# Box angles reduced by five fused VectorE steps during the first cross attention, with the distances moved there

### What is the reference?

```python
def box_relational_embedding(boxes):            # boxes (B, N, 4)
    x_min, y_min, x_max, y_max = jnp.split(boxes, 4, axis=-1)
    cx, cy = (x_min + x_max) * 0.5, (y_min + y_max) * 0.5
    w, h = x_max - x_min + 1.0, y_max - y_min + 1.0
    delta_x = jnp.log(jnp.clip(jnp.abs((cx - jnp.swapaxes(cx, 1, 2)) / w), 0.001, None))
    delta_y = jnp.log(jnp.clip(jnp.abs((cy - jnp.swapaxes(cy, 1, 2)) / h), 0.001, None))
    delta_w = jnp.log(w / jnp.swapaxes(w, 1, 2))
    delta_h = jnp.log(h / jnp.swapaxes(h, 1, 2))
    mul = 100.0 * jnp.stack([delta_x, delta_y, delta_w, delta_h], axis=-1)
    return jnp.concatenate([jnp.sin(mul), jnp.cos(mul)], axis=-1)
```

### What does the change do?

GpSimd's seven angle steps a pair become five on VectorE (product and sum fused in one instruction). Both absolute values become a mask of the sign bit. Distances, floors, logarithms and differences move from slots 0 to 3 to slots 3 to 5, the angles to slots 5 and 6, the bounds to slot 7; sines and cosines stay. The scratch in the experts' weights is gone, and with it the wait of their load for the angles.

```diff
@@ -8,6 +8,8 @@
 F32 = mybir.dt.float32
 BF16 = mybir.dt.bfloat16
 F32R = mybir.dt.float32r
+I32 = mybir.dt.int32
+NO_SIGN = 0x7FFFFFFF
 ALU = mybir.AluOpType
 ACT = mybir.ActivationFunctionType
 AX = mybir.AxisListType
@@ -34,9 +36,10 @@
 ANGLE_MAX = 3.1415925
 
 
-DISTANCE_AT, FLOOR_AT, LOG_AT = ((0, 1), (0, 3)), ((0, 3), (1, 1)), (3, 1)
-DIFFERENCE_AT, ANGLE_AT = ((3, 2), (3, 3)), (((3, 3), (4, 0)), ((4, 2), (5, 0)))
-BOUND_AT, SINE_AT, COSINE_AT = ((5, 0), (6, 0)), (7, 3), (8, 0)
+DISTANCE_AT, FLOOR_AT, LOG_AT = ((3, 2), (3, 3)), ((4, 1), (4, 2)), (4, 3)
+DIFFERENCE_AT = ((5, 0), (5, 1))
+ANGLE_AT = (((5, 2), (5, 3), (6, 0)), ((6, 1), (6, 2), (6, 3)))
+BOUND_AT, SINE_AT, COSINE_AT = ((7, 0), (7, 1)), (7, 3), (8, 0)
 
 
 
@@ -197,9 +200,9 @@
     PB = NB // 2
     K = 64
     W = NJ * S
-    ANGLE_STEPS = 7 * PB
-
-    def __init__(self, core, emb, scratch):
+    ANGLE_STEPS = 5 * PB
+
+    def __init__(self, core, emb):
         NJ, PB, W = self.NJ, self.PB, self.W
         self.core, self.dram, self.emb = core, core.dram, emb
         used = 0
@@ -217,7 +220,8 @@
         self.quarter_turn = core.quarter_turn
 
         self.sines, self.cosines = self.pos, core.lev_mem[:, PB * W:2 * PB * W]
-        self.turns, self.off = scratch[:, 0:PB * W], scratch[:, PB * W:2 * PB * W]
+
+        self.turns = self.cosines[:, (PB - 1) * W:PB * W]
         self.s_in = core.sem("geo_boxes_loaded")
         self.s_pre = core.sem("geo_prepared")
         self.s_inv = core.sem("geo_sizes_inverted")
@@ -280,34 +284,12 @@
             pool.wait_ge(self.s_dist, 2 * q + 1)
             pool.tensor_tensor(t, t, self.grid(self.size, q, 0, K), ALU.mult).then_inc(self.s_dist, 1)
 
-        def angle(q, part):
-
-
-            t, m, off, n = self.pair(pos, q), self.pair(self.turns, q), self.pair(self.off, q), 7 * q
-            if part == 0:
-                pool.wait_ge(self.s_log, 2)
-                pool.wait_ge(self.s_diff, q + 1)
-                pool.tensor_scalar(t, t, 100.0, 0.0, ALU.mult, ALU.add).then_inc(self.s_ang, 1)
-                pool.wait_ge(self.s_ang, n + 1)
-                pool.tensor_scalar(m, t, float(1 / (2 * np.pi)), MAGIC, ALU.mult, ALU.add).then_inc(self.s_ang, 1)
-                pool.wait_ge(self.s_ang, n + 2)
-                pool.tensor_scalar(m, m, 1.0, -MAGIC, ALU.mult, ALU.add).then_inc(self.s_ang, 1)
-            else:
-                for step, turn in enumerate((TWO_PI_HI, TWO_PI_LO)):
-                    pool.wait_ge(self.s_ang, n + 3 + 2 * step)
-                    pool.tensor_scalar(off, m, -turn, 0.0, ALU.mult, ALU.add).then_inc(self.s_ang, 1)
-                    pool.wait_ge(self.s_ang, n + 4 + 2 * step)
-                    pool.tensor_tensor(t, t, off, ALU.add).then_inc(self.s_ang, 1)
-
         def quarter(k, g):
             if (k, g) == (-1, 0):
                 prepare()
             for q in range(self.PB):
                 if (k, g) == DISTANCE_AT[q]:
                     distance(q)
-                for part in range(2):
-                    if (k, g) == ANGLE_AT[q][part]:
-                        angle(q, part)
         return quarter
 
     def vector(self, v):
@@ -317,8 +299,7 @@
 
             t = self.pair(pos, q)[0:K]
             v.wait_ge(self.s_dist, 2 * q + 2)
-            v.scalar_tensor_tensor(out=t, in0=t, scalar=-1.0, in1=t, op0=ALU.mult, op1=ALU.max)\
-                .then_inc(self.s_floor, 1)
+            v.tensor_scalar(t.bitcast(I32), t.bitcast(I32), NO_SIGN, None, ALU.bitwise_and).then_inc(self.s_floor, 1)
             v.wait_ge(self.s_floor, 2 * q + 1)
             v.tensor_scalar(t, t, 0.001, None, ALU.max).then_inc(self.s_floor, 1)
 
@@ -327,14 +308,34 @@
             v.tensor_tensor(self.by_pairs(pos, q, K, 128), self.grid(self.lo, q, K, 128),
                             self.columns(self.lo_j, q, K, 128), ALU.subtract).then_inc(self.s_diff, 1)
 
+        def angle(q, part):
+
+            t, m, n = self.pair(pos, q), self.turns, 5 * q
+            if part == 0:
+                v.wait_ge(self.s_log, 2)
+                v.wait_ge(self.s_diff, q + 1)
+                v.tensor_scalar(t, t, 100.0, None, ALU.mult).then_inc(self.s_ang, 1)
+                v.wait_ge(self.s_ang, n + 1)
+                v.tensor_scalar(m, t, float(1 / (2 * np.pi)), MAGIC, ALU.mult, ALU.add).then_inc(self.s_ang, 1)
+            elif part == 1:
+                v.wait_ge(self.s_ang, n + 2)
+                v.tensor_scalar(m, m, MAGIC, None, ALU.subtract).then_inc(self.s_ang, 1)
+                v.wait_ge(self.s_ang, n + 3)
+                v.scalar_tensor_tensor(out=t, in0=m, scalar=-TWO_PI_HI, in1=t, op0=ALU.mult, op1=ALU.add)\
+                    .then_inc(self.s_ang, 1)
+            else:
+                v.wait_ge(self.s_ang, n + 4)
+                v.scalar_tensor_tensor(out=t, in0=m, scalar=-TWO_PI_LO, in1=t, op0=ALU.mult, op1=ALU.add)\
+                    .then_inc(self.s_ang, 1)
+
         def bound(q):
 
             t = self.pair(pos, q)
-            v.wait_ge(self.s_ang, self.ANGLE_STEPS // self.PB * (q + 1))
+            v.wait_ge(self.s_ang, self.ANGLE_STEPS)
             v.tensor_scalar(t, t, ANGLE_MAX, -ANGLE_MAX, ALU.min, ALU.max).then_inc(self.s_abs, 1)
             v.wait_ge(self.s_abs, 2 * q + 1)
-            v.scalar_tensor_tensor(out=self.pair(self.cosines, q), in0=t, scalar=-1.0, in1=t, op0=ALU.mult,
-                                   op1=ALU.max).then_inc(self.s_abs, 1)
+            v.tensor_scalar(self.pair(self.cosines, q).bitcast(I32), t.bitcast(I32), NO_SIGN, None, ALU.bitwise_and)\
+                .then_inc(self.s_abs, 1)
 
         def quarter(k, g):
             if (k, g) == (-1, 3):
@@ -345,6 +346,8 @@
                     floor(q)
                 elif (k, g) == DIFFERENCE_AT[q]:
                     difference(q)
+                elif (k, g) in ANGLE_AT[q]:
+                    angle(q, ANGLE_AT[q].index((k, g)))
                 elif (k, g) == BOUND_AT[q]:
                     bound(q)
         return quarter
@@ -2260,7 +2263,7 @@
             rope = rope_phase(core, st, experts.hid[:, :, :, :].rearrange("p a c n -> p (a c n)"))
         experts0 = experts.layer(0, cross0.tail, 0)
         levels = levels_phase(core, stack, lambda b: (experts.s_xn, b // HB + 1))
-        geometry = Geometry(core, emb, experts.w2[:, :, :, :].rearrange("p e c n -> p (e c n)"))
+        geometry = Geometry(core, emb)
         cross1 = cross_phase(core, stack, 1, lambda b: (levels.tail.xn_ready, b - NB + 1),
                              lambda b: (levels.tail.x_moved, b - NB + 1), "f1_router", emb,
                              experts.hid[:, 0, :, :].rearrange("p c n -> p (c n)"),
@@ -2286,8 +2289,6 @@
                 experts.load_b2(sp, 0)
                 experts.load_w1(sp, 0, 2)
                 experts.load_w1(sp, 0, 3)
-
-                sp.wait_ge(geometry.s_ang, geometry.ANGLE_STEPS)
                 experts.load_w2(sp, 0)
                 experts.load_w1(sp, 1, 0)
                 experts.load_w1(sp, 1, 1)
```

### What did one profiled run look like?

The page is one execution under the profiler, slowest core; times in us unless marked ns, Lnnn a source line. Parts: engine busy times, 40 slices in busy tenths (PEclk is TensorE's granted clock), DMA queues, the critical chain, the costliest instruction groups (busy, mean ns, idle before and its releaser), DMA issues.

```text
span 440.8 us, 9367 instructions; the slowest of 8 cores (434.9 to 440.8 us)
## 1 busy us (share of the span) xinstructions
PE 394.3 (89%) x3691; PEld 347.4 (79%) x3691; DVE 279.2 (63%) x748; ACT 201.8 (46%) x423; POOL 93.3 (21%) x124
## 2 busy tenths in 40 slices
PE   6598979999997998898787989899999999999995
PEld 2244657979877988897677978888999898998994
DVE  4899775896563437648386799744655557623734
ACT  1167765353349446557025244433343324544451
POOL 2701178920000004321103543202000000000000
PEclk9979979999999999999596995979999999999999
DMA  7900110081004780000071300001010000000000
GB/s 185 280 6 3 48 49 1 1 220 70 0 2 190 204 239 18 1 3 1 1 196 46 99 17 36 0 2 48 1 49 1 0 1 3 1 0 1 13 2 12
DMA packets 20795, 22.63 MB, mean 51 GB/s; under 512 B 3216, under 2 KB 15760, under 8 KB 20752
## 3 DMA queue, kind: packets, MB, share of 16 engines
q1 hardware_dynamic: 20752, 22.03, 17.1%
HBM read 19.66 MB, written 2.36 MB: 50 GB/s over the span
## 4 chain that ended last, share of the span: by engine, by line
PE 68%; DVE 19%; issue 6%; ACT 4%; DMA 1%; POOL 0%; SPq 0%; POOLq 0%; DVEq 0%; ACTq 0%
PE bank L1508 13%; PE bank L961 7%; PE bank L940 6%; PE bank L1006 4%; PE bank L981 4%; PE bank L1495 3%; PE bank L1496 3%; PE bank L1029 3%; PE bank L1497 3%; PE bank L1886 3%; PE bank L1867 2%; PE bank L994 2%; DVE rope_top L685 2%; DVE levels_probsT L2112 2%; DVE rope_shifted L689 1%
## 5 line engine op out<-in xcount | busy, mean ns | idle before, releaser
L1508 PE MATMUL bank<-experts_w,experts_hidden 128*128 128x128 f32 x512 | 65.7, 284 | 4.5 <-DVE experts_acc L1648 4.5
L1508 PEld LDWEIGHTS bank<-experts_w,experts_hidden 128*128 128x128 f32 x512 | 62.9, 200 | 5.0 <-issue 5.0
L1557 ACT ACTIVATE experts_hidden<-bank,experts_b 128x256 f32<-128x256 f32 x128 | 50.2, 476 | 27.4 <-PE bank L1497 26.8
L1648 DVE SCALAR_TENSOR_TENSOR experts_acc<-bank,experts_gates,experts_acc 128x128 f32<-128x128 f32 x64 | 19.5, 347 | 61.1 <-PE bank L1508 60.1
L1495 PE MATMUL bank<-experts_x_high,experts_w_high 128*128 128x256 f32 x128 | 38.4, 300 | 2.9 <-ACT experts_hidden L1557 2.8
L1264 ACT ACTIVATE probsT_mem<-bank 128x512 f32<-128x512 f32 x32 | 19.1, 596 | 47.3 <-PE bank L994 47.1
L961 PE MATMUL bank<-kT_mem,qT_mem 64*128 64x128 f32 x256 | 38.6, 293 | 0.0
L961 PEld LDWEIGHTS bank<-kT_mem,qT_mem 64*128 64x128 f32 x256 | 32.3, 195 | 7.1 <-issue 5.8
L1272 ACT ACTIVATE probs_mem<-shifted_mem 128x512 f32<-128x512 f32 x32 | 20.1, 628 | 38.6 <-DVE shifted_mem L1153 36.6
L1149 DVE TENSOR_REDUCE cross_top<-bank 128x4 f32<-128x512 f32 x32 | 22.0, 688 | 23.1 <-PE bank L961 23.0
L1496 PE MATMUL bank<-experts_x_low,experts_w_high 128*128 128x256 f32 x128 | 35.7, 279 | 0.0
(11 more groups left out here) (247 smaller groups left out, 844.7 us busy)
## 6 DMA issues: line engine op xcount, KB each, us to landing
experts_w<-in_f_w SPq DMA_DIRECT2D x8, 512.0 KB, 5.7
experts_w<-in_f_w SPq DMA_DIRECT2D x16, 256.0 KB, 5.5
box_features<-lev_mem SPq DMA_DIRECT2D x2, 1024.0 KB, 4.5
cross_feats<-box_features SPq DMA_DIRECT2D x16, 128.0 KB, 3.3
att_wq<-in_x_wq SPq DMA_DIRECT2D x2, 512.0 KB, 7.2
att_wk<-in_x_wk SPq DMA_DIRECT2D x2, 512.0 KB, 8.3
att_wo<-in_x_wo SPq DMA_DIRECT2D x2, 512.0 KB, 10.3
experts_b<-in_f_b SPq DMA_DIRECT2D x2, 512.0 KB, 7.7
```

Source lines behind the costliest of these rows:

```text
L1508: mm = pe.matmul(y_half(i)[:, t * D:(t + 1) * D], self.hid[:, i % 2, c, t * S:(t + 1) * S], self.w2[:, e, c, :], start=(c == 0), stop=(c = ...
L1557: act.activation(self.hid[:, i % 2, c, :], hidden_chunk(c), func, bias=self.b1[:, layer, e, c:c + 1]).then_inc(self.s_a, 1)
L1648: ins = v.scalar_tensor_tensor(out=at, in0=y_half(i)[:, t * D:(t + 1) * D], scalar=self.gates[:, tile % 2, t, e:e + 1], in1=at, op0=ALU.mu ...
```

### How fast was the old version?

| what | us |
|---|---|
| time, median of 3 runs (443.59 to 444.73) | 443.62 |
| span of the profiled execution (slowest core; the cores took 434.9 to 440.8) | 440.8 |
| PE busy (TensorE) | 394.3 (89%) |
| DVE busy (VectorE) | 279.2 (63%) |
| ACT busy (ScalarE) | 201.8 (46%) |
| POOL busy (GpSimd) | 93.3 (21%) |

### What happened to the run time?

Change in run time: +2.6%.

The change makes the kernel slower. The first comparison gave 457.71 us (median of 4 runs, 451.95 to 480.42) against 444.18 (ratio 1.0262, interval 1.0199 to 1.0325); repeated beside the experiments it gave 447.41 us (median of 11 runs, 444.92 to 466.95) against 443.95 (ratio 1.0081, 1.0052 to 1.0110). All ratios leave out slow runs, those in which the cores of one die took over 1% longer at a lower clock than the others, or which were over 1.5% above the fastest; the medians count every run. In the profile of the first comparison, 451.95 us, cores 6 and 7 were granted a clock of 0.81 from 142 to 301 us, which no core of the repeat's profile shows. What brings this level stays open.

The account below looks back on a forecast made before the run. VectorE was taken to carry the chain in the first self-attention (13 to 46 us), TensorE from 60 us on. The terms -3.7 - 3 - 1.5 - 2.5 + 4 = -6.7 us took 443.6 to 436.9 us, range 432 to 441.5.

Parts of the forecast that it names:

- The gain in the self-attention: First self-attention, VectorE's chain: rotation operations freed from GpSimd's distances save 3.7 us, floors that leave save 3 us.
- the first term: First self-attention: two small VectorE rotation operations run without GpSimd's distances beside them, about 3.7 us saved.
- The logarithms: They leave ScalarE's chain at 52.56 to 57.61 us and return during the cross attention: 1.5 us net gain.
- The floors: First self-attention: both pairs' floors leave VectorE's chain, 3.8 us, of which 3 us counted as saved.
- The angle steps: On VectorE, 9 us for both pairs, within some 16 us of work between 70 and 130 us costing 4 us.
- The clip and the mask: Absolute value of 3.25 us becomes a mask of about 0.68, saving 2.5 us; bounds counted in VectorE's 16 us.
- GpSimd's interference at 85 us: GpSimd's 20 us of angle steps vanish with their interference; the absolute value slowed beside them gives 2.5 us.
- The named way to the other side: Logarithms and VectorE pieces each stop TensorE's softmax fully, self-attention held by TensorE: 446 us; chance of slower 0.08.

### Why was the prediction wrong?

The main cause: the geometry's pieces were moved to places in the first cross attention where they stand directly ahead of what TensorE waits for next, and around these stops most cores ran at half clock. Taken out of the changed kernel one after another, the angle steps gave 4.1 us (447.41 to 443.35 us), the clip and the mask of slot 7 another 2.6 (to 440.78), the logarithms another 2.9 (to 437.86). Against the kernel before, measured beside them at 443.95 and 443.98 us, that is a gain of 6.1 us and costs of 9.6: 3.5 us slower. The split depends on the order: the logarithms alone taken out gave 3.3 us, in a single run. The prediction was 436.9 us, range 432 to 441.5, with 0.08 for slower.

Places in the execution are told below by the number of TensorE's matrix multiplication, whose order is the same in all these kernels; times there are medians of the eight cores.

- The gain in the self-attention: the size was right, one part of it for the reason given. The prediction priced 3.7 us for two rotation operations freed from GpSimd's interference and 3 for the floors that leave VectorE, 6.7 in all. Right behind the rotation the changed kernel is 4.1 us ahead, which confirms the first term (the operations take 0.23 and 0.29 us, not 1.93 and 2.34). At the 90th multiplication it is 6.3 us ahead, and with the distances and floors put back the lead is 0.9. The other 2.2 us hold the floors and also a half-clock stretch of 3.4 to 6.8 us at 20 us, which every core had before and none has after, and which the prediction did not count. How much of them is the floors is not shown, so that the total came out this near is in part luck. The kernel without the three costly groups ends 6.1 us ahead, so the gain is not eaten later by itself.
- The logarithms, the step that failed by the most in its own stretch. The prediction counted 1.5 us of net gain, since TensorE "has a little other work" when ScalarE is taken for 5 us. It has not: the copy of the transposed tokens stands behind the logarithms and their two table loads in ScalarE's order, and TensorE idles 2.93 us with the clock at half around it. The stretch from the 270th to the 360th multiplication took 20.6 us, 14.8 without the logarithms, 12.5 before: 5.8 us lost; with the VectorE pieces out too, taking them out gave 3.6 us there. Their leaving did free time at first, for TensorE's wait of 2.39 us near 59 us went with them and the lead grew by 2.5 us. Little of it was left at the 270th: from the 90th to there the kernel before needs 34.5 us and the changed one 34.8, in its repeat 33.6. GpSimd's distances, moved into this stretch, account for up to 1.4 us: the normalisation beside them took 1.49 us where it had taken 0.35, and TensorE's two stops there grew from 0.57 to 1.97 us in all. Most cores also dropped to half clock at 53 to 56 us.
- The floors, counted as a saving only. In their new place the second pair's floor stands directly ahead of a normalisation that TensorE waits for, and its mask took 1.90 us beside GpSimd, not 0.68. TensorE stops for 0.67 us there on every core and, on most, for 0.55 us ten multiplications on, where it did not stop before. No run took the floors out alone. The stretch that holds them lost 2.3 us (14.8 against 12.5) without the logarithms, and 4.4 (16.9) with the other two groups out as well, cores that dropped to half clock included.
- The angle steps, mis-priced as a share of busy time. The forecast was 4 us for all new VectorE work together, "a quarter" of 16 us, from VectorE's 60 to 80% busy; the pieces took 18.9 us. The angle steps alone cost 4.1 us, and with the clip and the mask 6.7. Where VectorE looked free, 1.9 us of angle steps delayed the softmax and the router's logits, whose bank the next multiplications needed, by enough to stop TensorE for 1.24 us.
- The clip and the mask, a step that was missing. They were treated as a saving (3.25 us to about 0.68, and the mask did take 0.69) and as a part of the 16 us, without asking about their new place in slot 7, where TensorE already waits 0.32 and 0.38 us for VectorE. In the kernel without angle steps the two waits are 0.67 and 0.85 us and 4.3 us are lost from the 630th to the 720th multiplication around them. On a core that drops to half clock 4.1 us are the clock, as another core with the same waits and full clock shows: 10.95 against 6.86 us for the same multiplications.
- GpSimd's interference at 85 us, right in kind, small in effect. Without angle steps on either engine the stretch from the 360th to the 540th multiplication took 23.2 us against 24.4 before, so at most 1.2 us came back; 2.5 had been counted.
- The clock was left out altogether. In the kernel before, the mean core spends 1.3 us at half clock (1.2 GHz) in stretches that start between 64 and 136 us; in the changed one 20.9 (9.4 and 11.5). Over the whole execution up to 425 us it is 39.7 us before and 51.2 after. Where TensorE is the limit, half the time at half clock is lost: the same 16 multiplications take 1.95 us at full and 3.6 to 3.8 at half clock.
- The named way to the other side. The prediction gave 446 us for the case that the logarithms and the VectorE pieces both stop TensorE in full and the self-attention is held by TensorE, and 0.08 to all slower outcomes. It had the right mechanism for the waits and lies 1.4 us from the repeated measurement, but that nearness is luck. Its own terms, 5 and 9 us lost against 9 saved, add up to 448.6 us and not 446, the gain in the self-attention did come, and the clock that ate it was not in it.

The first comparison's 457.71 us holds a further part, a granted clock of 0.81 on two cores of its profile, which the repeat's profile did not show. Its cause stays open.

### What carries over to other kernels?

Before moving a side task, look in the target stage not at busy shares but at each engine's order: which small instruction stands right behind the new piece, and is TensorE waiting for it. A block of ScalarE with two table loads (5.0 us here) belongs where the next thing behind it is not an input of TensorE. And price each new stop of TensorE in a dense stage with the clock that may follow: stops of 0.7 to 1.2 us cost up to 4 us on a core that dropped, and in every profiled run here in which VectorE pieces brought such stops after 100 us, six or more of the eight cores dropped.

### What did the runs show of the hardware?

- Whether TensorE drops to half clock after the same waits differs from core to core. In the kernel without angle steps two of eight cores kept 2.4 GHz through waits of 0.67 and 0.85 us and ended at 431.9 and 433.1 us; the other six ended at 435.8 to 441.7.
- In the changed kernel's core 0 the drop (76.3 us) comes just before the long idle time of 2.93 us, after shorter idle times of 0.67 and 0.55 us; on its core 2 the drop (70.2 us) even comes before the logarithms begin on ScalarE (71.5 us). Without the logarithms core 0 has 0.68 and 0.54 us at the same place and no drop, while three other cores do drop there. So the logarithms lengthen the stretch at half clock more surely than they start it; what exactly starts it stays open.
- A third level exists: 0.81 on cores 6 and 7 in the first comparison, from 142 us on, while cores 0 to 5 had none. The Trainium skill, page "TensorE: Matmul & The Clock Gate", section "Seeing it yourself", tells of a limiter at 13/16 of the clock that takes the whole die once three of its cores run dense multiplications. The level agrees (0.81); here it held two cores and not cores 4 and 5 of the same die.
- VectorE's single-input masks and scalings slow down beside GpSimd too: the mask of the second pair took 1.90 us while GpSimd's 2.35 us subtraction ran (69.51 to 71.86 us), against 0.68 for the first. The Trainium skill, page "SBUF — State Buffer", section "Who interferes with whom", has it that VectorE in a mode that takes two ports contends with GpSimd for a shared pair, that whoever issues first holds the pair for the whole instruction, and that the other is blocked until then. The order in the trace agrees: GpSimd began first (69.51 us), and the mask ended 0.54 us after it. That VectorE was in such a mode here is not shown. The moved work had kept one such collision.

```profile
66.11 0.68 DVE L302 TENSOR_SCALAR lev_mem<-lev_mem 64x1024 int32<-64x1024 int32 x1
...
70.50 1.90 DVE L302 TENSOR_SCALAR lev_mem<-lev_mem 64x1024 int32<-64x1024 int32 x1
```
